# Weights and statistics of three stages made in the stage ahead of each

### What is the reference?

```python
x = x + _L0_xattn_ref(_layernorm(x), ctx_4096, ...)      # 32 heads of 128, position bias
x = x + _L0_ffn_ref(_layernorm(x), ...)                  # gated layer
x = x + _L1_xattn_ref(_layernorm(x), ctx_4096, ...)      # patch attention
x = x + _L1_ffn_ref(_layernorm(x), ...)                  # int8 layer
x = x + _L2_xattn_ref(_layernorm(x), ctx_4096, ...)      # rotary attention
...

def _L0_ffn_ref(x, W_base, b_base, W_router, b_router, lora_A, lora_B):
    base_out = jnp.einsum('bsd,od->bso', x, W_base) + b_base
    logits = jnp.einsum('bsd,ed->bse', x, W_router) + b_router
    weights = sparsemax(logits)
    h = jnp.einsum('bsd,edr->bser', x, lora_A)
    return base_out + jnp.einsum('bser,bse,ero->bso', h, weights, lora_B)

def _L1_xattn_ref(qk, v, masks, Wq, bq, Wk, bk, Wv, bv, Wo, bo):
    # per patch of 128 columns: 8 heads of 8, softmax, exact GELU, output projection, mask
    # q, k: projections of qk; val: of v; 64 rows each, with biases
    ...

def _L1_ffn_ref(x, weight, weight_scales, bias):
    x_scale = jnp.max(jnp.abs(xf), axis=-1, keepdims=True) / 127.0
    q_x = jnp.clip(jnp.round(xf / x_scale), -128, 127)
    y = (q_x @ weight.T) * weight_scales[None, :] * x_scale
    return y.astype(jnp.float16) + bias
```

### What does the change do?

Weights go to memory that is free a stage earlier. The base and side weights are loaded and split by GpSimd during the last heads of the first attention. Projections, biases, zeroed key buffers and the first two context blocks of the patch stage are made in the gated layer; the first four value weights of the rotary stage are loaded and split at the end of the patch stage. The gated layer's TensorE order changes: side products interleave with the transposes, the base products of four blocks go into four output banks ahead of the lora products. The first half of the statistics of the int8 layer's norm is taken in the patch stage's tail; the second half follows the first quantisation. The patch stage loads the first row of the mask by itself.

```diff
@@ -507,6 +512,9 @@
                     load_bias(1)
                 if key[0] == "o" and key[1] + 2 < H:
                     load_bias(key[1] + 2)
+            sp.wait_ge(a_ready, made_count["v", QUADS - 1, NB - 1])
+            sp.dma_start(f0["raw_side"][:, :, :], side_in.rearrange("(c p) n -> p c n", p=P)).then_inc(side_loaded, 16)
+            sp.dma_start(f0["raw"][:, :, :], base_in.rearrange("(c p) n -> p c n", p=P)).then_inc(base_loaded, 16)
 
         @block.gpsimd
         def _(pool):
@@ -550,6 +558,25 @@
                 bs = slice(4 * t, 4 * t + 4)
                 nc.gpsimd.tensor_tensor(prob[:, bs, :], prob[:, bs, :], inv[:, bs, None].broadcast_to([P, 4, P]),
                                         ALU.mult).then_inc(norm_done, 1)
+
+            def prefetch_side():
+                pool.wait_ge(a_ready, made_count["v", QUADS - 1, NB - 1])
+                pool.wait_ge(side_loaded, 16)
+                nc.gpsimd.tensor_scalar(f0["side"][:, HI, :, :], f0["raw_side"][:, :, :], 1.0, 0.0, ALU.mult, ALU.add
+                                        ).then_inc(side_hi, 1)
+                pool.wait_ge(side_hi, 1)
+                nc.gpsimd.tensor_tensor(f0["side"][:, LO, :, :], f0["raw_side"][:, :, :], f0["side"][:, HI, :, :].bitcast(F32),
+                                        ALU.subtract).then_inc(low_done, 1)
+
+            def prefetch_base(c):
+                if c == 0:
+                    pool.wait_ge(o_ready, 2 * (H - 4))
+                    pool.wait_ge(base_loaded, 16)
+                nc.gpsimd.tensor_scalar(f0["base"][:, HI, c, :], f0["raw"][:, c, :], 1.0, 0.0, ALU.mult, ALU.add
+                                        ).then_inc(base_hi, 1)
+                pool.wait_ge(base_hi, c + 1)
+                nc.gpsimd.tensor_tensor(f0["base"][:, LO, c, :], f0["raw"][:, c, :], f0["base"][:, HI, c, :].bitcast(F32),
+                                        ALU.subtract).then_inc(low_done, 1)
 
             norm.set_half(nc)
             for n in range(4):
...
                     split(("k", h + 3))
+                if h == H - 4:
+                    prefetch_side()
+                elif h == H - 3:
+                    prefetch_base(0)
+                    prefetch_base(1)
+                elif h == H - 2:
+                    prefetch_base(2)
+                    prefetch_base(3)
+            pool.wait_ge(low_done, 1 + DC)
             ahead.set_half(nc)
             ahead.half_on_gpsimd(nc, pool, 0)
 
...
@@ -1679,14 +1723,13 @@
     with nc.Block() as block:
         @block.sync
         def _(sp):
-            for n, key in enumerate(weights):
-                if n >= 4:
-                    sp.wait_ge(split_done, n - 3)
+            weight_in, scales_in, bias_in = int8_in
+            sp.dma_start(words[:, :, :], weight_in.rearrange("(c p) n -> p c n", p=P)).then_inc(f_loaded, 16)
+            for n in range(4, len(weights)):
+                if n >= 8:
+                    sp.wait_ge(split_done, n - 7)
                 sp.dma_start(raw[:, n % 4, :], pieces_in[n, :, :]).then_inc(raw_loaded[n % 4], 16)
-                if n == 1:
-                    weight_in, scales_in, bias_in = int8_in
-                    sp.dma_start(words[:, :, :], weight_in.rearrange("(c p) n -> p c n", p=P)).then_inc(f_loaded, 16)
-                if n == 3:
+                if n == 7:
                     sp.dma_start(ws[:, :], scales_in.rearrange("(o n) -> o n", o=1).broadcast_to([P, D])).then_inc(f_loaded, 16)
                     sp.dma_start(f_bias[:, :], bias_in.broadcast_to([P, D])).then_inc(f_loaded, 16)
                     sp.dma_start(pos_i[:, :], pos_in.rearrange("(o b) t -> o (b t)", o=1).broadcast_to([P, NT])
@@ -1701,7 +1744,7 @@
         def _(pool):
             def split(key):
 
-                n = split_count[key] - 1
+                n = 3 + split_count[key]
...
                     src = src.rearrange("p (c n) -> p c n", c=DC)
-                if n < 4:
-                    pool.wait_ge(v_hi, n + 1)
-                else:
-                    pool.wait_ge(raw_loaded[n % 4], 16 * (n // 4 + 1))
-                    nc.gpsimd.tensor_scalar(dst[:, HI], src, 1.0, 0.0, ALU.mult, ALU.add).then_inc(split_own, 1)
-                    pool.wait_ge(split_own, n - 3)
+                pool.wait_ge(raw_loaded[n % 4], 16 * (n // 4))
+                nc.gpsimd.tensor_scalar(dst[:, HI], src, 1.0, 0.0, ALU.mult, ALU.add).then_inc(split_own, 1)
+                pool.wait_ge(split_own, n - 3)
                 nc.gpsimd.tensor_tensor(dst[:, LO], src, dst[:, HI].bitcast(F32), ALU.subtract).then_inc(split_done, 1)
 
             def add_turned(kind, n, half):
...
 
-            norm3.set_half(nc)
+            norm3.half_on_gpsimd(nc, pool, 1)
             norm.set_half(nc)
             nc.gpsimd.tensor_scalar(ident_bf[:, :], ident[:, :], 1.0, 0.0, ALU.mult, ALU.add).then_inc(mask_set, 1)
-            split(("v", 0))
-            split(("v", 1))
-            norm3.rstd_on_gpsimd(nc, pool)
-            split(("v", 2))
-            split(("v", 3))
             rounding.set_up_on_gpsimd()
             split(("v", 4))
             split(("v", 5))
...
 
-            for n in range(4):
-                act.wait_ge(raw_loaded[n], 16)
-                nc.scalar.activation(wv[0][:, HI, :, n, :], raw[:, n, :].rearrange("p (c n) -> p c n", c=DC), ACT.Copy
...
 
-            norm3.stats_on_vector(nc, norm_steps, x)
             dve.wait_ge(norm3.rstd_ready, 1)
-            dve.wait_ge(f_loaded, 48)
             for b in range(NB + 3):
+                if b == 4:
+                    dve.wait_ge(norm3.rstd_ready, 2)
                 if b < NB:
                     quantise(b)
+                if b == 0:
+                    for n in range(4, NB):
+                        norm3.take_on_vector(nc, n, x)
+                    norm3.half_on_vector(nc, dve, 1)
+                    dve.wait_ge(f_loaded, 48)
                 if 2 <= b < NB + 2:
                     weighted_int8(b - 2)
...
+    p_out = st.ps("p_out", [P, 4, BANK])
+    p_tr = st.ps("p_tr", [P, 2, BANK])
...
+            pool.wait_ge(w_hi, 1)
+            nc.gpsimd.tensor_tensor(w[:, LO, :], raw_w[:, :], w[:, HI, :].bitcast(F32), ALU.subtract).then_inc(w_done, 1)
+            pool.wait_ge(w_hi, 2)
+            nc.gpsimd.tensor_tensor(wo[:, LO, :], raw_o[:, :], wo[:, HI, :].bitcast(F32), ALU.subtract).then_inc(w_done, 1)
+            pool.wait_ge(rows_done, 4)
+            pool.wait_ge(w_done, 2)
...
             ahead.half_on_gpsimd(nc, pool, 0)
 
         @block.tensor
         def _(pe):
-            norm.on_tensor(pe)
-            pe.wait_ge(side_split, 1)
-            for b in range(NB):
+            def side_products(b):
+                pe.wait_ge(norm.lo_done, b + 1)
                 if b >= 2:
                     pe.wait_ge(side_used, b - 1)
                 for c in range(DC):
                     ins = mm3(nc, p_side[:, b % 2, 0:SIDE], lambda p: h_t[:, p, c, b * P:(b + 1) * P],
                               lambda p: side[:, p, c, :], c == 0, c == DC - 1)
                 ins.then_inc(side_ready, 1)
-            pe.wait_ge(base_split, 4)
+
+            def base_products(b):
+                if b >= 4:
+                    pe.wait_ge(out_used, b - 3)
+                for c in range(DC):
+                    mm3(nc, p_out[:, b % 4, :], lambda p: h_t[:, p, c, b * P:(b + 1) * P],
+                        lambda p: base[:, p, c, :], c == 0, False)
+
+            def turned(t):
+                for i in range(4):
+                    ins = nc.tensor.transpose(p_tr[:, t, i * P:(i + 1) * P], low[:, 4 * t + i, :], ident[:, :])
+                ins.then_inc(tr_ready, 1)
+
+            def lora_products(b):
+                pe.wait_ge(tr_lo, b // 4 + 1)
+                ins = mm3(nc, p_out[:, b % 4, :], lambda p: gated[:, p, b, :], lambda p: lora_b[:, p, :], False, True)
+                ins.then_inc(out_ready, 1)
+
+            for b in range(4):
+                norm.transposes(pe, b)
+            for b in range(4, NB):
+                norm.transposes(pe, b)
+                side_products(b - 4)
+            for b in range(4, NB):
+                side_products(b)
+            for b in range(3):
+                base_products(b)
+            pe.wait_ge(gate_ready, 1)
+            turned(0)
+            turned(1)
+            base_products(3)
+            pe.wait_ge(lora_split, 2)
             for b in range(NB):
-                if b >= 2:
-                    pe.wait_ge(out_used, b - 1)
-                for c in range(DC):
-                    mm3(nc, p_out[:, b % 2, :], lambda p: h_t[:, p, c, b * P:(b + 1) * P],
-                        lambda p: base[:, p, c, :], c == 0, False)
-                if b % 4 == 0:
-
-                    pe.wait_ge(gate_ready, 1)
-                    for i in range(4):
-                        ins = nc.tensor.transpose(p_tr[:, b // 4, i * P:(i + 1) * P], low[:, b + i, :], ident[:, :])
-                    ins.then_inc(tr_ready, 1)
```

(179 more changed lines are left out.)

136 lines of the change are left out of this document (64 added, 72 removed).

### What does the profiler show before the change?

The page is one execution under the profiler, slowest core; times in us unless marked ns, Lnnn a source line. Parts: engine busy times, 40 slices in busy tenths (PEclk is TensorE's granted clock), DMA queues, the critical chain, the costliest instruction groups (busy, mean ns, idle before and its releaser), DMA issues. The chain is left out here.

```text
span 2994.3 us, 44541 instructions
## 1 busy us (share of the span) xinstructions
PE 2819.8 (94%) x16161; PEld 2447.1 (82%) x16196; DVE 1994.8 (67%) x3525; ACT 1429.6 (48%) x3473; POOL 1330.8 (44%) x1190
## 2 busy tenths in 40 slices
PE   7999999999977896999999998997999999999998
PEld 6888888888866795778888886886898998999886
DVE  6787778877774787879999975345445444454445
ACT  3665656566531574135454442213554554545541
POOL 6455545545431663565655540003444444434441
PEclk9999999999997897999999999999999999999999
DMA  4121122212121002111111103101011000000010
GB/s 132 49 70 56 56 61 63 66 45 64 45 83 50 18 5 71 30 41 47 43 43 43 37 20 120 43 11 36 22 29 29 26 22 26 29 18 29 22 33 29
DMA packets 77927, 131.84 MB, mean 44 GB/s; under 512 B 10128, under 2 KB 23696, under 8 KB 77328
## 3 DMA queue, kind: packets, MB, share of 16 engines
q1 hardware_dynamic: 68208, 112.09, 12.4%
q10 hardware_dynamic: 9504, 16.91, 1.7%
HBM read 114.23 MB, written 14.75 MB: 43 GB/s over the span
## 5 line engine op out<-in xcount | busy, mean ns | idle before, releaser
L89 PE MATMUL a_pa<-a_wo,a_ot 128*128 128x512 f32 x2304 | 538.1, 391 | 15.3 <-issue 9.3
L89 PEld LDWEIGHTS a_pa<-a_wo,a_ot 128*128 128x128 f32 x2304 | 431.2, 188 | 109.7 <-issue 18.0
L364 DVE SCALAR_TENSOR_TENSOR a_nf_acc<-a_nf_t,a_nf_acc 128x512 f32<-128x512 bf16 (+1 forms) x462 | 400.6, 867 | 35.2 <-ACT a_nf_t L317 5.0
L89 PE MATMUL a_pa<-h_t,a_wqk 128*128 128x512 f32 x1536 | 372.8, 395 | 1.7 <-DVE h_t L777 1.7
L317 ACT ACTIVATE a_nf_t<-a_nf_w,a_nf_shifts 128x512 bf16<-128x512 f32 (+1 forms) x495 | 321.0, 708 | 58.6 <-DVE a_nf_acc L364 33.4
L89 PEld LDWEIGHTS a_pa<-h_t,a_wqk 128*128 128x128 f32 x1536 | 282.0, 188 | 55.9 <-DVE h_t L777 1.9
L89 PE MATMUL a_pa<-a_wv,ctx_t 128*128 128x512 f32 x960 | 232.7, 399 | 29.6 <-POOL a_wv L534 16.0
L89 PEld LDWEIGHTS a_pa<-a_wv,ctx_t 128*128 128x128 f32 x960 | 180.6, 191 | 67.0 <-issue 16.0
L89 PE MATMUL a_pa<-ctx_t,a_wqk 128*128 128x512 f32 x960 | 224.7, 390 | 2.5 <-POOL a_wqk L1728 2.2
L1033 POOL TENSOR_TENSOR a_prob<-a_prob,a_inv 128x512 f32<-128x512 f32 x128 | 132.7, 1058 | 208.5 <-DVE a_inv L1439 208.5
L89 PEld LDWEIGHTS a_pa<-ctx_t,a_wqk 128*128 128x128 f32 x960 | 179.6, 188 | 41.3 <-POOL a_wqk L1728 4.2
(11 more groups left out here) (357 smaller groups left out, 6081.4 us busy)
## 6 DMA issues: line engine op xcount, KB each, us to landing
a_raw<-in_a_w SPq DMA_DIRECT2D x288, 256.0 KB, 2.6
a_nf_w<-in_nf ACTq DMA_DIRECT2D x32, 256.0 KB, 2.7
nf_rounded<-a_nf_acc ACTq DMA_DIRECT2D x32, 256.0 KB, 2.0
f_rows<-nf_rounded SPq DMA_DIRECT2D x22, 256.0 KB, 3.0
ctx_kept<-ctx_t SPq DMA_DIRECT2D x1, 4096.0 KB, 16.6
ctx_t<-ctx_kept SPq DMA_DIRECT2D x1, 4096.0 KB, 14.5
f_cols<-nf_rounded SPq DMA_DIRECT2D x11, 256.0 KB, 3.8
a_ctx_raw<-in_ctxt SPq DMA_DIRECT2D x4, 512.0 KB, 6.9
```

Of the source, the lines that this page charges most:

```text
L89: ins = nc.tensor.matmul(out, lhs(a), rhs(b), start=first and i == 0, stop=last and i == 2)
L364: ins = nc.vector.scalar_tensor_tensor(acc, t, c, acc, inner, outer)
```

### How long did it take before?

| | |
|---|---|
| time, median of 3 | 2998.06 us |
| the profiled execution's own time | 2996.1 us |
| its span | 2994.3 us, mean granted TensorE clock 0.976 |
| busy: TensorE, VectorE, ScalarE, GpSimd | 2819.8, 1994.8, 1429.6, 1330.8 us |

### Faster or slower?

The kernel now needs 1.1% less time.

The changed kernel took 2967.12 us (median of 4 runs, 2960.17 to 2971.59) beside 2997.97 us of before: ratio 0.9894, 95% interval 0.9879 to 0.9908, 30.9 us less. The profiled execution took 2960.17 us, with a span of 2958.3 us and a mean granted clock of 0.982 (before 2994.3 us and 0.976). The spans of the two traces therefore differ by 36.0 us.

What follows compares the result with a forecast made beforehand. The prediction took TensorE to be idle for want of preparation, not of work, in three stretches. Its terms, 10 + 8.5 - 1.5 + 4 - 0.5 = 20.5 us of gain, gave 2977.5 us, range 2967 to 2987 us.

Steps and rivals of the forecast that it cites:

- 10 in the gated layer: Gated layer: prepared weights, interleaved side products and covered gates end the last lora product near 947 us, not 957.4 us.
- 8.5 at the start of the patch stage: Patch stage start: with weights, zeros and context ready and the mask row loaded alone, scores come 8 to 9 us sooner.
- 4 in the rotary stage: Rotary stage: value product starts some 9 us sooner, VectorE still waits for scales and bias; one quantisation ahead gains 4 us.
- 1.5 in the patch tail: Patch stage's tail: taking statistics there costs perhaps 1.5 us.
- 0.5 in the first attention's tail: First attention's tail: GpSimd's splits may cost 0.5 us.
- the forecast's step: Gated layer: side products end near 911 us, then four base products at about 4 us each run to 927 us.
- Covering the gates' chain: Gated layer: with four output banks, three first base products cover the sparsemax chain and its transposes; bank wait 2 us.

### Why the direction was right and the gain too small in the forecast

The forecast added up 20.5 us of gain: 10 in the gated layer, 8.5 at the start of the patch stage, 4 in the rotary stage, less 1.5 in the patch tail and 0.5 in the first attention's tail. Measured were 30.9 us by the medians, 36.0 us between the two profiled runs. The median, 2967.12 us, lies just at the lower end of the range of 2967 to 2987 us; a repeat of the four runs gave 2960.27 us, below it. One term accounts for the miss: the gated layer gained 26.2 us, 16 us more than forecast.

**The main cause** of the larger gain is TensorE's clock in the gated layer. In the kernel before, TensorE paused for 4.85 us between the transposes of the normed x and the side products (lora_A and router); its granted clock fell in the pause from 1.00 to 0.50 and stayed there for some 20 us, though TensorE was busy all that time. The change both takes the wait for weights away and feeds side products in between the transposes; the clock then rises at about 890 us and stays at 1.00 to the end of the layer. Each side product takes 0.112 us instead of 0.214 us, 9.8 us over the 96 of them, and each of the first two base blocks 2.8 us instead of some 4.15 us. So some 12.5 of the layer's 26.2 us are the clock; 4.85 us are the pause itself, and 6.9 us the waits for the gates (2.45, 4.76 and 1.41 us before, 1.69 us for an output bank now). That the pause is the cause was shown by filling it in the kernel before with 48 additional transposes: 2989.20 us instead of 3000.18 us, with the side products at 10.9 us instead of 20.7 us, the layer 9.8 us shorter and no weight prepared ahead. That the prepared weights alone do not do it was shown by putting the old order back in the changed kernel, all transposes ahead of all side products: a pause of 1.73 us was left, the side products took 18.7 us, and the kernel 2973.28 us instead of 2960.27 us.

**Where the forecast's step failed.** It kept the low clock for the gated layer: it placed the end of the side products near 911 us (a start 7 us sooner and 3 us more for the transposes between them, its own terms, would give 912.6 us) and ran four base blocks at about 4 us each to 927 us. The side products ended at 902 us, and the four blocks with the transposes of the gates between them took 11.9 us instead of 16 us: 9 and 4 of the 16 us missed. In the trace of before the clock fell in the very pause that the change removes (0.82 from 893 to 896 us, 0.50 behind it); the forecast took the pause away and kept the slow products that followed from it. The Trainium skill, "TensorE: Matmul & The Clock Gate", Part 1, says that the throttled state is the default and that activity releases it. The trace of before agrees for the fall in idle time. For the release it agrees only in part: the clock stayed at 0.50 through 20 us of uninterrupted side products and rose only some 2.5 us into the base products behind them (0.69 from 917 to 920 us); the measurement decides here.

**Covering the gates' chain was right in kind.** The forecast let base blocks in four output banks cover the computation of the gates and their transposes, with 2 us left for a bank. The waits for the gates and for their split, 2.45 and 4.76 us before, are gone, with 1.69 us left for an output bank. Part of that is VectorE's order: its eight additions of the bias, 4.90 us, stood ahead of the first split and come behind it now; how much that is by itself no run shows. The rest is the base blocks: with only one of them issued ahead instead of four, 2.92 and 0.72 us of waiting came back, the clock fell to 0.50 towards the end of the first of them, and the layer was 4.9 us longer.

**The patch stage was right:** 8.5 us forecast, 8.7 us measured up to the first scores. VectorE's first two applications of the norm went from 7.47 to 1.00 us, and GpSimd no longer clears the key buffers beside them; no run puts the clearing back alone, so that it is the reason is read from the traces and not shown. The first projection starts 2.9 us behind the first application instead of 10.1 us, which is 7.2 of the 8.7 us. What remains ahead of the scores is, in the main, VectorE's placing of the keys, 6.04 us. The tail of the stage, with the statistics, cost more than forecast: 2.7 us instead of 1.5 us, and the loop ahead of it was 0.7 us shorter.

**The rotary stage was right in its mechanism:** 4 us forecast, 5.0 us measured from the start of the stage to the end of the int8 layer. TensorE's first value product came with the start of the stage, 10.3 us sooner than before, but VectorE still waited for the scales and the bias until 9.3 us into the stage, where it had waited until 10.3 us before, with one quantisation done ahead of it. TensorE's early start is half given back: its int8 products go at the pace of VectorE's quantisations, and these stand until the slowest load has landed. This too is read from the traces; no run changes this stage alone.

**The first attention's tail lost more than forecast:** 1.2 us instead of 0.5 us. GpSimd splits base weights ahead of the last output weights, and TensorE waited 3.30 us for these instead of 1.46 us. Its last 48 products began 0.4 us sooner than before all the same, but took 12.79 us instead of 11.16 us, the first of them at the low clock (0.50 from 870 to 873 us, where it was 1.00 before). So the loss is the clock again, not the wait by itself; that the longer wait brought the clock down no run shows.

**What stays open.** Of eight runs of the changed kernel four took 2960 us to within 0.5 us, three 2971 us to within 1 us, and one 2963.67 us; the three of 2971 us have a mean clock of 0.977 or 0.978 and the four of 2960 us 0.982. Which stretch of theirs ran at the low clock no trace shows. The profiled run is one of 2960 us, which is the main reason why the median gain, 30.9 us, is below the 36.0 us between the traces.

### What carries over to other kernels?

When a change closes a pause in front of a busy stretch, read the granted clock of that stretch in small windows: what runs at 0.50 behind the pause may run at 1.00 once the pause is gone, and that can be worth more than the pause. A few additional products in the gap tell the clock's share from that of the waits, without rebuilding anything: here 48 transposes in the gap gave 11.0 us. And an early start for one engine is worth only as much as the slowest load that the others still wait for allows: here TensorE started 10.3 us sooner and kept 5.0 us.

### What did the runs show of the hardware that was not expected?

The 128x136 side products showed both levels for long stretches: when they started at 1.00 they ran on at 1.00 (96 in 10.9 us, clock 1.00), and when the clock had fallen they ran on at 0.50 (96 in 20.5 us, clock 0.50), although TensorE was busy without a break in both. With all transposes ahead of the side products and the weights ready, a pause of only 1.73 us went before the second course. There the fall came some 2 us after TensorE had resumed, not in the pause: they began at 892.87 us, and the clock was 0.69 from 894 to 897 us and 0.50 behind that. In the changed kernel the clock rose from 0.50 to 1.00 at about 890 us, within the first twelve of them (889.78 us on), which stood right behind transposes.
